# Low and high weight parts moved to GpSimd, later expert loads, and shorter small layers in an eight-core hybrid network

## Chip, cores and metric

The kernel runs on 8 cores of one Trainium2 chip as one launch. The time is device microseconds of the slowest core, the median of three runs.

## The reference

Eight layers on x of shape (4, 256, 256), each of the form x = x + layer(layernorm(x)): a Mamba-like mixer (48 heads of 64, state 128, convolution of 4 taps), an expert layer (16 routed experts of which 4 count, and a shared one of 512), a recurrent layer, the same expert layer again, block attention with decays, an expert layer with 8 experts of which 2 count, dilated attention, and that expert layer again.

```python
x = x + _L0_attn_a_ref(_layernorm(x), ...)   # mixer: z, xc, B, C, dt = split(xn @ in_proj.T)
x = x + _L0_ffn_ref(_layernorm(x), ...)      # 16 experts, 4 per token, and a shared one
x = x + _L0_attn_b_ref(_layernorm(x), ...)   # state = state * w + exp(-u * sigmoid(k)) * v
x = x + _L0_ffn_ref(_layernorm(x), ...)
x = x + _L1_attn_a_ref(_layernorm(x), ...)   # o = (q k' * decay) v, out = (u * rms(o)) @ W_out.T
x = x + _L1_ffn_ref(_layernorm(x), ...)      # 8 experts, 2 per token
x = x + _L1_attn_b_ref(_layernorm(x))        # softmax attention in segments of 64, stride 2
x = x + _L1_ffn_ref(_layernorm(x), ...)
```

## The kernel before

Two cores share one batch element. Each core computes layers 1 to 4 for all 256 tokens (two tiles of 128), and from layer 5 on only its own 128 tokens. The order of the work on each engine is written out by hand: one block for each of SyncE (SP, all transfers), GpSimd, ScalarE (act), VectorE (dve) and TensorE (pe), tied together by semaphores that count up. An engine that waits holds everything behind it in its block.

**The mixer** goes in 12 steps (`STEPS`): 6 groups of 8 heads, each with two tiles of tokens, so that step n is group n // 2, tile n % 2. Even steps also make the state at the tile's end. In each step TensorE (L1421 to L1452) computes two units of channels for the next group (`up`, L1323), the gate z (`project_z`, L1376), the mix M @ XTOK (L1434), transposes the gated result G of the step before (L1405), multiplies by the state (L1443; even steps also L1448), transposes the two new units (`to_tokens`, L1341) and multiplies the step before by the output weights (`project_out`, L1415). The channel and gate products are made in three passes with a high part of the weights (a cast to fp32r) and a low part (weight minus high part): WXH and WXL for channels, WZH and WZL for gates.

Who makes these parts: ScalarE casts WXH in each step (`channels_high`, L650) and WZH in each odd step (`gates_high`, L698, behind the exponential of the decays; in step 9 ahead of the convolution's tanh). VectorE subtracts WXL (L1017) between its transposed output (L973) and Y0 (L1022). GpSimd subtracts WZL (L504) as the last thing of an odd step. GpSimd's own list of a step (L492) is gate (Y L475 and G L480 of the step before), in even steps XS (L458), then XD (L448), in even steps H (L467). ScalarE ends a step with `decay_exp` (L635), `z_tanh` (L641), `tokens_out` (XTOK, L614) and `squares` (L648), the last two swapped in even steps. VectorE begins one with M (L999), whose two operands lie in SBUF.

SP's list (L364) issues for each step the decay rows (RBE), in turn channel weights WX or gate weights WZ with H0, output weights WO, and in steps 2 to 11 one pair of experts (WU2 and WD2, 768 KB) for the layer after; at n = 4 the constants of the later layers. Transfers of one queue land in the order of issue, more or less.

**Behind the mixer**: `mixer_out` (L1037) adds the result to X, `tile_statistics` and `tile_normalised` (L895, L899) normalise a tile, GpSimd computing the scale (L409, L410). The recurrent layer (from L1160) ends with a product KS, a scan over all 256 tokens (L1182), one product for each tile (L1558), an add to X (L1185) and the statistics. Layer 5 multiplies the masked scores for four row blocks one after the other (`attend`, L1606, L1612). `own_experts` (L1224, L1651) multiplies four of the eight experts by their shares ahead of the down product and sums them in one PSUM bank (L1678); the other four have a product each (L1673) and are added with a scale by VectorE (L1243). The dilated attention (from L1251) normalises two halves of 64 rows (L1258), transposes, and computes scores (L1696). Where TensorE would be idle, `keep_warm` (L1293) issues products of zeros, whose result nobody reads.

Of the kernel before, what the change touches and what calls it, by code (L numbers as in the profile page):

```python
# [14 lines left out]
FP32 = mybir.dt.float32  # L15
# [7 lines left out]
P = 128  # L23
D = 256
# [37 lines left out]
TAKEN = 3e38  # L62

# [17 lines left out]
def program(nc, x, consts, last_consts, rows, cols, wx, wz, wbcdt, wout, chan, state, inw, h0, small, w3, wo3, t3,  # L81
            wu2, wd2, wu6, bu6, wd6, wg6, bd6, w5, wo5, out):
    ctx = ExitStack()
    with ctx:
# [99 lines left out]
        XAL, XAT = (Y1[:, 1, n * P:n * P + P] for n in range(2, 4))  # L184
# [113 lines left out]
        def down6_bank(e):  # L298

            return PS[(3, 5, 6, 0)[e]][:, 0:D]  # L300
# [16 lines left out]
        def _(sp):  # L317
# [27 lines left out]

            sp.dma_start(X[:, :, :], x.rearrange("(t p) d -> p t d", p=P)).then_inc(x_loaded, 16)
# [17 lines left out]
            for n in range(2, STEPS + 1):  # L364
# [9 lines left out]
                if n < STEPS:  # L374
                    q = n - 2
                    two = slice(2 * q, 2 * q + 2)
                    sp.dma_start(WU2[:, two, :], wu2[:, two, :]).then_inc(w2_loaded[q // 2], 16)
                    sp.dma_start(WD2[:, two, :], wd2[:, two, :]).then_inc(w2_loaded[q // 2], 16)
                if n == 4:
# [8 lines left out]
                    sp.dma_start(SLOPE[:, :], rows[3 * NH + D:3 * NH + D + LH].partition_broadcast(P)).then_inc(small_loaded, 16)  # L388
            sp.dma_start(BU6[:, :], bu6).then_inc(last_loaded, 16)
# [13 lines left out]
        def _(pool):  # L403
# [176 lines left out]
        def _(act):  # L580
# [117 lines left out]
            def gates_high(g):  # L698

                act.wait_ge(wz_loaded[g % 2], 16 * (g // 2 + 1))  # L700
                act.wait_ge(z_in_psum, NT * g)
                act.copy(WZH[:, :, :], WZ[:, g % 2, :, :]).then_inc(wzh_ready, 1)  # L702

            for n in range(STEPS):
# [12 lines left out]
                if n + 1 == STEPS - NT:  # L717
                    gates_high(NG - 1)
# [9 lines left out]
                if c == NT - 1 and n + 1 < STEPS - NT:  # L728
                    gates_high((n + 1) // NT)
# [4 lines left out]
                for u in units if n else ():  # L734
                    tokens_out(u)
# [83 lines left out]
            act.activation(KS, KS, ACT.Exp, scale=T3[:, 1:2], bias=T3[:, 1:2]).then_inc(kexp_ready, 1)  # L819
            features_high(1)  # L820
# [22 lines left out]
            act.wait_ge(o5_in_psum, 4)  # L843
# [23 lines left out]
            act.copy(XAT, PS[6][:, 0:P]).then_inc(xat_ready, 1)  # L867
# [15 lines left out]
        def _(dve):  # L883
# [109 lines left out]
            for n in range(STEPS):  # L993
# [19 lines left out]
                following = group_units(n + 1)  # L1013
                if n and following:

                    dve.wait_ge(wxh_ready, n + 1)
                    dve.tensor_tensor(WXL[:, :, :], unit_weights(following[0]), WXH[:, :, :].bitcast(FP32), op=ALU.subtract).then_inc(wxl_ready, 1)  # L1017
# [170 lines left out]
            for t in range(NT):  # L1188
# [24 lines left out]
            dve.wait_ge(o5_in_psum, 4)  # L1213
# [10 lines left out]
            def own_experts(f):  # L1224
# [5 lines left out]
                chain.link(dve.tensor_scalar(CW[:, 0:E6 // 2, 0], LR[:, 0, 0:E6 // 2], 0.5, None, ALU.mult))  # L1230
# [560 lines left out]
```

## Time and profile before

| | |
|---|---|
| median of 3 runs | 309.11 us (308.64 to 310.38) |
| the profiled execution's own time | 308.57 us |
| its span (core 0, the slowest) | 306.8 us; the cores' spans go from 301.7 to 306.8 |
| busy in the span | PE 91%, DVE 74%, ACT 59%, POOL 60% |
| the mixer's steps on core 0 | from 24.7 (first M) to 131 us |
| granted TensorE clock (page, 40 slices) | 9 tenths or more in all but the second slice (5) |
| statistics of one tile (L896 and L897, at 198.15 us) | 0.43 + 0.18 us |
| last masked scores of layer 5 (L1206) | ready at 260.53 us |
| WXL by VectorE (L1017) | 8 times, 681 / 710 / 1211 ns (min, median, max) |

Times are microseconds from the first instruction of the core. A row of the order of time gives start, duration, engine, line, operation, output<-inputs, shape and count; a bracket behind it gives the idle time of the engine ahead of it, and what ended that. PE is TensorE's matmul, DVE VectorE, ACT ScalarE, POOL GpSimd. Matmuls overlap, so that their durations are longer than the distance from one start to the next.

### The profile page before, as it was taken

To read this page: it belongs to the slowest core of one execution; us is meant where nothing else is said; L and a number is where in the kernel's file an instruction comes from. 1 tells how busy PE (TensorE), PEld (TensorE's weight loads), DVE (VectorE), ACT (ScalarE), POOL (GpSimd) and SP (SyncE) were. 2 spreads that over 40 slices of the span, in tenths; PEclk is the share of its full clock that TensorE was granted. 3 is DMA by queue.
4 is the path that set the end of the run, shared out by engine and by line. 5 is a ranking of instruction groups with operands and counts; after the bars stand their busy time and mean duration, and the time that the engine had idled before them with its cause. 6 is when DMAs were issued, how large, how long until landed. Compare 5 with 4: busy or idle time off the path is not lost.

```text
span 306.8 us, 5565 instructions; the slowest of 8 cores (301.7 to 306.8 us)
## 1 busy us (share of the span) xinstructions
PE 279.7 (91%) x1820; PEld 229.1 (75%) x1828; DVE 227.7 (74%) x536; ACT 182.4 (59%) x493; POOL 185.3 (60%) x193
## 2 busy tenths in 40 slices
PE   5898989998999998969999996889999979999995
PEld 2786878766777786739899993479999968584573
DVE  3387999877999985955999986559999856246434
ACT  2399997976979887147798850256777513021120
POOL 3373589574794989248999998467999621101000
PEclk9599999999999999999999999999999999999999
DMA  6969999797867560009300000000000000000000
GB/s 111 260 231 203 212 315 204 186 291 275 285 208 260 195 240 4 0 2 319 126 2 3 0 3 0 1 0 2 0 3 3 0 0 2 0 2 0 0 2 18
DMA packets 11133, 30.46 MB, mean 99 GB/s; under 512 B 2232, under 2 KB 3168, under 8 KB 10720
## 3 DMA queue, kind: packets, MB, share of 16 engines
q1 hardware_dynamic: 11104, 30.10, 32.9%
q8 instruction: 15, 0.25, 0.3%
q14 instruction: 14, 0.11, 0.1%
HBM read 29.91 MB, written 0.18 MB: 98 GB/s over the span
## 4 chain that ended last, share of the span: by engine, by line
PE 42%; DVE 11%; ACT 5%; POOL 4%; issue 3%; POOLq 0%; ACTq 0%; DVEq 0%
PE BANKS L1497 5%; PE BANKS L1498 5%; PE BANKS L1499 5%; PE BANKS L1296 3%; PE BANKS L1656 3%; PE BANKS L1519 2%; PE BANKS L1520 2%; PE BANKS L1521 2%; PE BANKS L1311 2%; POOL rstd L410 1%; ACT RBE L629 1%; PE BANKS L1678 1%; PE BANKS L1415 1%; PE BANKS L1673 1%; DVE XD L1102 1%
## 5 line engine op out<-in xcount | busy, mean ns | idle before, releaser
L510 POOL TENSOR_TENSOR UL<-WU,UH 128x512 fp32r<-128x512 f32 x40 | 51.6, 1291 | 10.7 <-ACT UH L751 8.9
L1497 PE MATMUL BANKS<-XH,UH 128*128 128x256 f32 x152 | 43.0, 283 | 0.0
L1498 PE MATMUL BANKS<-XL,UH 128*128 128x256 f32 x152 | 42.6, 280 | 0.0
L1499 PE MATMUL BANKS<-XH,UL 128*128 128x256 f32 x152 | 42.6, 280 | 0.0
L516 POOL TENSOR_TENSOR DL<-WD,DH 128x256 fp32r<-128x256 f32 x40 | 29.6, 741 | 1.4 <-ACT DH L756 1.4
L629 ACT ACTIVATE RBE<-RBE,ncum 128x128 f32<-128x128 f32 x88 | 27.9, 393 | 2.1 <-DMA RBE<-cum_rows 2.1
L1499 PEld LDWEIGHTS BANKS<-XH,UL 128*128 128x128 f32 x152 | 28.8, 189 | 0.0
L1497 PEld LDWEIGHTS BANKS<-XH,UH 128*128 128x128 f32 x152 | 28.6, 188 | 0.0
L1498 PEld LDWEIGHTS BANKS<-XL,UH 128*128 128x128 f32 x152 | 28.6, 188 | 0.0
L1296 PE MATMUL BANKS<-zerob 128*128 128x512 bf16 x99 | 26.2, 395 | 1.7 <-DVE zerob L912 1.2
L1122 DVE SCALAR_TENSOR_TENSOR X<-BANKS,CW,X 128x256 f32<-128x256 f32 x64 | 27.7, 475 | 0.0
L409 POOL TENSOR_SCALAR rstd<-mv 128x1 f32<-128x1 f32 (+1 forms) x14 | 3.7, 266 | 35.7 <-DVE mv L892 25.1
L926 DVE SCALAR_TENSOR_TENSOR CV<-BANKS,CH,CV 128x256 f32<-128x256 f32 x60 | 24.7, 473 | 0.2
L1434 PEld LDWEIGHTS BANKS<-XTOK,M 128*128 128x128 f32 x192 | 23.1, 191 | 2.4 <-issue 1.0
L751 ACT CAST UH<-WU 128x512 fp32r<-128x512 f32 x40 | 24.4, 614 | 0.0
L1415 PE MATMUL BANKS<-WO,GTR 128*128 128x256 f32 x96 | 23.3, 385 | 1.0 <-issue 0.6
L1434 PE MATMUL BANKS<-XTOK,M 128*128 128x64 f32 x192 | 22.9, 272 | 0.7 <-DVE M L999 0.6
L1519 PE MATMUL BANKS<-DH,FH 128*128 128x256 f32 x76 | 21.6, 284 | 1.2 <-DVE FL L1113 1.2
L504 POOL TENSOR_TENSOR WZL<-WZ,WZH 128x1024 fp32r<-128x1024 f32 x5 | 11.9, 2380 | 17.2 <-ACT WZH L702 17.2
L1102 DVE SCALAR_TENSOR_TENSOR XD<-XD,BANKS 128x256 f32<-128x256 f32 x40 | 16.7, 419 | 7.2 <-ACT XD L773 4.2
L999 DVE TENSOR_TENSOR M<-RBE,GT 128x1024 f32<-128x1024 f32 x12 | 20.8, 1731 | 1.5 <-ACT RBE L635 1.5
L1520 PE MATMUL BANKS<-DL,FH 128*128 128x256 f32 x76 | 21.5, 283 | 0.0
(291 smaller groups left out, 774.7 us busy)
## 6 DMA issues: line engine op xcount, KB each, us to landing
RBE<-cum_rows SPq DMA_DIRECT2D x11, 512.0 KB, 6.9
WU<-in_wu SPq DMA_DIRECT2D x10, 512.0 KB, 9.6
WX<-in_wx SPq DMA_DIRECT2D x6, 512.0 KB, 9.3
WZ<-in_wz SPq DMA_DIRECT2D x6, 512.0 KB, 9.6
WO<-in_wout SPq DMA_DIRECT2D x6, 512.0 KB, 9.5
WD<-in_wd SPq DMA_DIRECT2D x10, 256.0 KB, 10.4
H<-in_h SPq DMA_DIRECT2D x6, 256.0 KB, 9.6
WX<-in_w SPq DMA_DIRECT2D x1, 1024.0 KB, 6.7
```

The source lines that it names most:

```text
L510: pool.tensor_tensor(UL[:, n % RING, :], WU2[:, n % N2, :], UH[:, n % RING, :].bitcast(FP32), op=ALU.subtract).then_inc(ul_ready, 1)
L516: pool.tensor_tensor(DL[:, n % DRING, :], WD2[:, n % N2, :], DH[:, n % DRING, :].bitcast(FP32), op=ALU.subtract).then_inc(dl_ready, 1)
L629: ins = act.activation(E[:, c, h, :], sums, ACT.Abs, bias=ncum[:, c, g * GH + h:g * GH + h + 1])
L1122: ins = dve.scalar_tensor_tensor(X[:, t, :], PS[4 + d % 4][:, t * D:t * D + D], CW[:, e, t:t + 1], X[:, t, :], ALU.mult, ALU.add)
L1296: pe.matmul(bank, zerob[:, 0:P], zerob[:, :], start=True, stop=True)
L1415: ins = pe.matmul(PS[7][:, c * D:c * D + D], GTR[:, c, k * P:k * P + P], WO[:, g % 2, k, :], start=False, stop=n == STEPS - 1 and k == GC ...
L1434: ins = pe.matmul(PS[2][:, of_head], M[:, c, h, :], XTOK[:, g % 2, c, of_head], start=True, stop=True)
L1497: pe.matmul(to, high, XH[:, k, :], start=k == 0, stop=False)
L1498: pe.matmul(to, high, XL[:, k, :], start=False, stop=False)
L1499: ins = pe.matmul(to, low, XH[:, k, :], start=False, stop=k == KD - 1)
L1519: pe.matmul(to, FH[:, s % 3, tokens], DH[:, s % DRING, :], start=first, stop=False, skip_group_check=True)
L1520: pe.matmul(to, FH[:, s % 3, tokens], DL[:, s % DRING, :], start=False, stop=False, skip_group_check=True)
```

## The change

The words of the change: "As the try with GpSimd's gate weight cast and later expert loads; the low parts of the channel weights by GpSimd behind its products of the step". In words, beginning with the steps:

- GpSimd subtracts WXL of the next step (`channels_low`) behind XD and H, and casts WZH itself ahead of WZL. VectorE's WXL and ScalarE's `gates_high` go.
- ScalarE reads XTOK ahead of the z tanh in odd steps.
- SP loads a pair of experts only in odd steps (five), the other five behind the loop.
- `mixer_out(1)` stands ahead of the first normalisation.
- Recurrent layer: TensorE adds the residual by a product with the identity, the scan is in two parts, the statistics read PSUM, ScalarE copies X; 9 filler products become 5.
- Layer 5: the four row blocks go in two pairs, whose products alternate.
- `own_experts`: only two experts (`SHARED6`) have their share multiplied in ahead; the other six are scaled and added by VectorE, four of them last.
- Dilated attention: one normalisation for all 128 rows, two transposes of 64 rows, one copy out; 14, 8 and 5 filler products become 12, 7 and 4.

```diff
@@ SP
+            def load_experts(q):
+                two = slice(2 * q, 2 * q + 2)
+                sp.dma_start(WU2[:, two, :], wu2[:, two, :]).then_inc(w2_loaded[q // 2], 16)
+                sp.dma_start(WD2[:, two, :], wd2[:, two, :]).then_inc(w2_loaded[q // 2], 16)
...
-                if n < STEPS:
-                    q = n - 2
...
+                if n % 2:
+                    load_experts(n // 2 - 1)
...
+            for q in range(N2 // 4, N2 // 2):
+                load_experts(q)
             sp.dma_start(BU6[:, :], bu6).then_inc(last_loaded, 16)
@@ GpSimd
+            def channels_low(n):
+                pool.wait_ge(wxh_ready, n)
+                pool.tensor_tensor(WXL[:, :, :], unit_weights(group_units(n)[0]), WXH[:, :, :].bitcast(FP32), op=ALU.subtract).then_inc(wxl_ready, 1)
...
                 if n and n % NT == 0:
                     left_of_state(n // NT)
+                if n and group_units(n + 1):
+                    channels_low(n + 1)
                 if n % NT == NT - 1 and n + 1 < STEPS:
                     g = (n + 1) // NT
+                    pool.wait_ge(wz_loaded[g % 2], 16 * (g // 2 + 1))
+                    pool.wait_ge(z_in_psum, NT * g)
+                    pool.tensor_copy(WZH[:, :, :], WZ[:, g % 2, :, :]).then_inc(wzh_ready, 1)
                     pool.wait_ge(wzh_ready, g)
@@ ScalarE
-                if n + 1 == STEPS - NT:
-                    gates_high(NG - 1)
...
                     decay_exp(n + 1)
-                if c == NT - 1 and n + 1 < STEPS - NT:
-                    gates_high((n + 1) // NT)
+                if c:
+                    for u in units:
+                        tokens_out(u)
                 if n:
                     z_tanh(n)
...
-                for u in units if n else ():
+                for u in units if n and not c else ():
                     tokens_out(u)
...
+            for t in range(NT):
+                act.wait_ge(out3_in_psum, t + 1)
+                act.wait_ge(stats_ready, norm_seen(4, t))
+                act.copy(X[:, t, :], PS[(2, 4)[t]][:, 0:D]).then_inc(residual_ready, 1)
@@ VectorE
-                following = group_units(n + 1)
-                if n and following:
-                    dve.wait_ge(wxh_ready, n + 1)
-                    dve.tensor_tensor(WXL[:, :, :], unit_weights(following[0]), ...).then_inc(wxl_ready, 1)
...
             tile_statistics(0, X[:, 0, :])
+            mixer_out(1)
             tile_normalised(1, 0, 0, X[:, 0, :])
-            mixer_out(1)
...
-            dve.tensor_tensor_scan(ST, T3[:, 0:1].to_broadcast([64, T]), KS, 0.0, ALU.mult, ALU.add).then_inc(states_ready, 1)
+            for t in range(NT):
+                tokens = slice(t * P, t * P + P)
+                dve.tensor_tensor_scan(ST[:, tokens], ..., KS[:, tokens], ST[:, P - 1:P] if t else 0.0,
+                                       ALU.mult, ALU.add).then_inc(states_ready, 1)
+                dve.wait_ge(states_ready, t + 1)
             for t in range(NT):
                 dve.wait_ge(out3_in_psum, t + 1)
-                dve.tensor_tensor(X[:, t, :], PS[(2, 4)[t]][:, 0:D], X[:, t, :], op=ALU.add).then_inc(residual_ready, 1)
+                tile_statistics(t, PS[(2, 4)[t]][:, 0:D])
+            for t in range(NT):
                 dve.wait_ge(residual_ready, NT * 2 + t + 1)
-                tile_statistics(t, X[:, t, :])
...
+                hidden_silu(0)
+                dve.wait_ge(silu6_ready, 2 * f + 1)
+                dve.wait_ge(shares_in_psum, f + 1)
+                dve.tensor_tensor(HF[:, 0:SHARED6, :], HF[:, 0:SHARED6, :], PS[4]..., op=ALU.mult).then_inc(gate6_ready, 1)
+                chain.link(add_down(2))
+                hidden_silu(1)
+                chain.link(add_down(3))
                 dve.wait_ge(out6_in_psum, f + 1)
+                chain.link(dve.scalar_tensor_tensor(XO, PS[2][:, 0:D], 0.5, XO, ALU.mult, ALU.add))
+                for e in range(4, E6 - 1):
+                    chain.link(add_down(e))
+                add_down(E6 - 1).then_inc(layer_done, 1)
@@ TensorE
+            for t in range(NT):
+                pe.matmul(PS[(2, 4)[t]][:, 0:D], ident, X[:, t, :], start=True, stop=False)
+            keep_warm(PS[3], 5)
...
-            for r in range(4):
-                attend(r)
+            attend((0, 1))
+            attend((2, 3))
...
-            keep_warm(PS[7], 14)
+            keep_warm(PS[7], 12)
```

## Rows read from the trace of the kernel before

**Rows 1.** Cores: us from first to last instruction, mean granted clock.

```profile
core 0: 306.8 us, clock 0.989
...
core 5: 305.6 us, clock 0.988
```

**Rows 2.** Steps of core 0: length, busy us (x), clock, DMA share, GB/s.

```profile
68.64:79.23 10.59, 8.89 (x53) 6.87 (x53) 7.89 (x16) 7.87 (x21) 4.46 (x4) 1.00 0.81 290
...
88.74:97.53 8.79, 8.37 (x54) 7.00 (x53) 8.01 (x16) 7.57 (x20) 4.80 (x4) 1.00 0.70 240
97.53:107.06 9.53, 9.25 (x55) 7.48 (x55) 9.39 (x15) 8.47 (x24) 8.96 (x7) 1.00 0.55 194
```

**Rows 3.** TensorE of core 0 in order of time, steps 8 and 9.

```profile
102.86 0.66 PE L1405 MATMUL BANKS<-K,G 128*128 128x128 f32 x4 [0.19 <-POOL G L480]
...
104.22 1.02 PE L1448 MATMUL BANKS<-XS,BN 128*128 128x512 f32 x2
...
105.52 1.89 PE L1415 MATMUL BANKS<-WO,GTR 128*128 128x256 f32 x8
107.06 0.47 PE L1334 MATMUL BANKS<-XH,WXH 128*128 128x256 f32 x1
...
113.54 1.89 PE L1415 MATMUL BANKS<-WO,GTR 128*128 128x256 f32 x8
```

**Rows 4.** GpSimd of core 0 in order of time, step 8.

```profile
96.79 2.38 POOL L504 TENSOR_TENSOR WZL<-WZ,WZH 128x1024 fp32r<-128x1024 f32 x1 [3.85 <-ACT WZH L702]
99.13 2.27 POOL L475 TENSOR_TENSOR Y<-Y 128x512 f32<-128x512 f32 x1
101.53 1.28 POOL L480 TENSOR_TENSOR G<-Y,SZ 128x512 f32<-128x512 f32 x1
...
103.78 1.05 POOL L448 TENSOR_TENSOR XD<-XTOK,ROW 128x512 f32<-128x512 f32 x1
104.78 1.50 POOL L467 TENSOR_TENSOR H<-H,eend 128x512 f32<-128x512 f32 x1
```

**Rows 5.** Waits of core 0 for transfers: us in total, times, longest.

```profile
ACT RBE L629 <- DMA RBE<-cum_rows: 2.1, 1, 2.1
ACT WXH L656 <- DMA WX<-in_wx: 1.8, 1, 1.8
```

**Rows 6.** Groups by form: busy us, mean ns, idle before.

```profile
L439 POOL TENSOR_TENSOR WXL<-WX,WXH 128x512 fp32r<-128x512 f32 x1 | 1.3, 1271 | 0.1
...
L434 POOL CAST WZH<-WZ 128x1024 fp32r<-128x1024 f32 x1 | 1.0, 1036 | 4.3 <-DMA WZ<-in_wz 4.3
```

**Rows 7.** VectorE of core 0 in order of time, step 8.

```profile
97.84 2.41 DVE L999 TENSOR_TENSOR M<-RBE,GT 128x1024 f32<-128x1024 f32 x1
```

**Rows 8.** Waits of core 5 for transfers: us in total, times, longest.

```profile
ACT RBE L629 <- DMA RBE<-cum_rows: 0.7, 1, 0.7
```

**Rows 9.** VectorE of core 0 in order of time, end of the mixer.

```profile
135.15 0.48 DVE L1040 SCALAR_TENSOR_TENSOR X<-BANKS,SS,X 128x256 f32<-128x256 f32 x1
```

**Rows 10.** Core 0 in order of time, recurrent layer.

```profile
196.22 0.68 DVE L1182 TENSOR_TENSOR_SCAN G<-T,G 64x256 f32<-64x256 f32 x1
...
197.69 0.42 DVE L1185 TENSOR_TENSOR X<-BANKS,X 128x256 f32<-128x256 f32 x1 [0.79 <-PE BANKS L1558]
...
200.93 0.41 DVE L901 TENSOR_SCALAR XN<-X,mv,rstd 128x256 f32<-128x256 f32 x1 [0.72 <-POOL rstd L410]
```

**Rows 11.** TensorE of core 0 in order of time, layer 5.

```profile
259.54 2.46 PE L1612 MATMUL BANKS<-WU,Y 128*32 128x128 f32 x32
```

**Rows 12.** Core 0 in order of time, from 269 us on.

```profile
281.45 1.89 PE L1296 MATMUL BANKS<-zerob 128*128 128x512 bf16 x8
...
283.27 0.64 PE L1696 MATMUL BANKS<-RBE,Y 128*32 128x256 f32 x8
...
296.88 1.06 PE L1667 MATMUL BANKS<-K,LR 128*128 128x128 f32 x8
...
300.93 2.04 DVE L1243 SCALAR_TENSOR_TENSOR H<-BANKS,CW,H 128x256 f32<-128x256 f32 x4
```

More of the change, by code:

```diff
@@ L62 @@
 TAKEN = 3e38
+SHARED6 = 2
 IDENT, TRI, FIRST_END = 0, 128, 256
@@ L183, in program @@
         XA = sb("XA", [P, 8, LD + 1])
-        XAL, XAT = (Y1[:, 1, n * P:n * P + P] for n in range(2, 4))
+        XAT = Y1[:, 1, 3 * P:4 * P]
         XE, E7 = decays[:, 0:8, :], HF[:, 0:2, :].rearrange("p a t -> p (a t)").rearrange("p (h t) -> p h t", h=8)
@@ L1554, in _ @@
             ins.then_inc(kv_in_psum, 1)
-            keep_warm(PS[3], 9)
-            pe.wait_ge(states_ready, 1)
             for t in range(NT):
-                pe.matmul(PS[(2, 4)[t]][:, 0:D], ST[:, t * P:t * P + P], WO3[:, :], start=True, stop=True).then_inc(out3_in_psum, 1)
+                pe.matmul(PS[(2, 4)[t]][:, 0:D], ident, X[:, t, :], start=True, stop=False)
+            keep_warm(PS[3], 5)
+            for t in range(NT):
+                pe.wait_ge(states_ready, t + 1)
+                pe.matmul(PS[(2, 4)[t]][:, 0:D], ST[:, t * P:t * P + P], WO3[:, :], start=False, stop=True).then_inc(out3_in_psum, 1)
             keep_warm(PS[3], 5)
@@ L1604, in scores, with attend @@
                           start=True, stop=True).then_inc(sc_in_psum, 1)
-            def attend(r):
-                pe.wait_ge(p_ready, r + 1)
+            def attend(pair):
+                pe.wait_ge(p_ready, pair[-1] + 1)
                 for g in range(2):
-                    o = PS[4][32 * r:32 * r + 32, g * P:g * P + P]
                     for j in range(2):
-                        ins = pe.matmul(o, V5[:, 8 * g + 2 * r + j, :], SCO[:, r, g, j, :], start=False, stop=j == 1, skip_group_check=True)
+                        for r in pair:
+                            ins = pe.matmul(PS[4][32 * r:32 * r + 32, g * P:g * P + P], V5[:, 8 * g + 2 * r + j, :], SCO[:, r, g, j, :],
+                                            start=False, stop=j == 1, skip_group_check=True)
                 ins.then_inc(o5_in_psum, 1)
@@ L1664, in own_experts, with down @@
                         pe.wait_ge(weights_ready, f + 1)
-                        for m in range(E6 // 2):
-                            ins = pe.matmul(PS[4][:, m * P:m * P + P], LR[:, 0, E6 // 2 + m:E6 // 2 + m + 1].to_broadcast([P, P]), ident, start=True, stop=True)
+                        for m in range(SHARED6):
+                            ins = pe.matmul(PS[4][:, m * P:m * P + P], LR[:, 0, m:m + 1].to_broadcast([P, P]), ident, start=True, stop=True)
                         ins.then_inc(shares_in_psum, 1)
                         pe.transpose(PS[7][0:8, 256:256 + P], LR[:, 0, 0:E6], ident).then_inc(scores_in_psum, 1)
+                def down(e):
+                    pe.matmul(down6_bank(e), HF[:, e, :], WD6[:, e, :], start=True, stop=True).then_inc(down6_in_psum, 1)
                 pe.wait_ge(silu6_ready, 2 * f + 1)
-                for e in range(E6 // 2):
-                    pe.matmul(down6_bank(e), HF[:, e, :], WD6[:, e, :], start=True, stop=True).then_inc(down6_in_psum, 1)
+                down(2)
+                down(3)
                 pe.wait_ge(scores_ready, f + 1)
@@ L1676, in own_experts @@
                 pe.wait_ge(gate6_ready, f + 1)
-                for e in range(E6 // 2, E6):
-                    ins = pe.matmul(PS[2][:, 0:D], HF[:, e, :], WD6[:, e, :], start=False, stop=e == E6 - 1)
+                for e in range(SHARED6):
+                    ins = pe.matmul(PS[2][:, 0:D], HF[:, e, :], WD6[:, e, :], start=False, stop=e == SHARED6 - 1)
                 ins.then_inc(out6_in_psum, 1)
+                pe.wait_ge(silu6_ready, 2 * f + 2)
+                for e in range(4, E6):
+                    down(e)
             upward_bias(0)
@@ L1686, in _ @@
             own_experts(0)
-            keep_warm(PS[7], 14)
+            keep_warm(PS[7], 12)
             pe.wait_ge(xal_ready, 1)
-            pe.transpose(PS[6][:, 0:P], XAL, ident).then_inc(xat_in_psum, 1)
-            keep_warm(PS[7], 8)
+            for par in range(2):
+                rows_ = slice(64 * par, 64 * par + 64)
+                ins = pe.transpose(PS[5 + par][:, 0:64], XNO[rows_, par * P:par * P + P], ident[rows_, rows_])
+            ins.then_inc(xat_in_psum, 1)
+            keep_warm(PS[7], 7)
             pe.wait_ge(xat_ready, 1)
```

49 lines of the change are left out of this document (20 added, 29 removed).

## The prediction

> **What bounds the kernel now.** I read the span and clock per core first, then the busy time by stage, then each engine's instructions in order of time. Core 0 is the slowest with 306.8 us [rows 1]; the profiled execution took 308.57 us, 1.77 more than its span and 0.54 under the median of 309.11. TensorE runs at the full granted clock in the steps and is busy nearly all of them [rows 2]: two steps (one pair, 88.74 to 107.06) take 8.79 + 9.53 = 18.3 us. What TensorE has to issue is less. An odd step without waits runs from its first channel product at 107.06 to its last output product at 113.54, and one such block takes 1.54 (105.52 to 107.06): 8.0 us. An even step has the state product more (0.86): 8.9. So 16.9 us a pair are work and 1.4 are small waits [rows 3]: for ScalarE's XTOK at the start of an even step, for the low gate weights, and for GpSimd's G (0.19 and latency). The reason for the last two is GpSimd: it idles 3.85 us until ScalarE has made WZH, subtracts WZL, and only then comes to Y and G [rows 4]. Core 0 has two waits of its own for transfers, 2.1 and 1.8 us [rows 5].
>
> Behind the mixer (from 131 us on) the two expert stages are TensorE at work without gaps and are not edited; the norms and small layers between are chains of short operations, where each removed piece counts in full.
>
> **Steps, what moves.** ScalarE loses WZH (1.0 us in each odd step) and does XTOK ahead of the z tanh. XTOK then starts as soon as the exponential is done, about 1.5 us earlier, and the wait at the even step's start goes. VectorE loses eight WXL, 0.68 to 1.21 each (table of the profile); it was busy 9.39 of the even step's 9.53 [rows 2] and is less so afterwards. GpSimd gains WXL, 1.27 each, and WZH, 1.04 in each odd step [rows 6]. Each queue that these pass: WXL stands behind XD (odd) or H (even) and waits for the high part that ScalarE makes early in the step; behind it stand only WZH and WZL, and then the next gate. TensorE's next channel products wait for WXL.
>
> GpSimd's pair now, from start to start: Y 1.40, G 1.23, XD 1.00 and WXL 1.23, twice: 9.7; XS and H 2.1; WZH and WZL 1.1 + 2.34 = 3.4; together 15.2 [rows 4, 6]. M on VectorE shares with it: M takes 2.41 beside WZL, and the Y behind it 2.27 where the equal product G takes 1.28 [rows 4, 7]. So every M that meets a busy GpSimd holds it 1.0, and a GpSimd that is always busy meets both: 17.2, with 0.2 for handing over, **17.4 us a pair**. That is over TensorE's 16.9, so GpSimd is the new bound of the steps, by a little; the last in line is WXL at the end of an even step and G after WZL. Four pairs (steps 1 to 8) gain 18.3 - 17.4 = 0.9 each: 3.6. In step 9 the high gate weights were cast while ScalarE waited for the convolution anyway, and now XTOK (0.55) stands ahead of the tanh; ScalarE's chain sets steps 10 and 11, so I charge 0.1. Net 3.5. Bounds: 16.9 (GpSimd hidden, 5.5 net) and 18.3 (nothing).
>
> The Trainium skill (GPSIMD Engine Reference, section 4.1 Engine selection) speaks against this move: it puts two-input elementwise work on VectorE and calls GpSimd about twice slower. By that, an estimate, WXL would cost 2 x 0.68 = 1.36 and the forecast would be some 0.7 us later.
>
> **Transfers.** By step 4 two expert pairs fewer are queued, 1.5 MB, by step 6 three (2.3 MB). At the 290 GB/s of the step in which core 0 waits for WX (68.64) [rows 2] these are 5 to 8 us of queue, more than the 2.1 and 1.8 that core 0 waited. I take both waits as gone. But the time is that of the slowest core: core 5 at 305.6, of which 0.7 is such a wait too, comes next [rows 1, 8]; 306.8 to 304.9 is **1.9**. Bounds 0 and 2.8. The five late pairs (3.8 MB) go out near 100 us and take about 13 us at that rate; the first of their weights is used beyond 140 us. That cover of 25 us makes them free; without it the expert stage would wait up to 13. The output weights of the last group stay ahead of them in SP's queue, and the later loads wait for the mixer's end as before.
>
> **Mixer end.** The second residual sum (0.48) moves from behind the first normalisation into VectorE's wait for GpSimd's scale [rows 9]: **0.45**.
>
> **Recurrent layer.** The residual enters PSUM by four identity matmuls in place of four of nine filler ones, at nothing: TensorE waits there for the scan. The scan (0.68) is split; the first half I put at 0.4 (bounds 0.34 and 0.68), so the first product and what follows comes 0.28 earlier. The add of 0.42 ahead of each tile's statistics goes, since they read PSUM: the first start at 197.4, two of 0.61 and the steps between end at 198.65 instead of 199.8. GpSimd's two scales, one after the other, give the second normalisation at 200.0 instead of 200.93 [rows 10]: **0.9** (bounds 0.5 and 1.3). ScalarE's copies of X (0.37 each) lie beside GpSimd's scales.
>
> **Attention.** The 32 products of 128x32 take 2.46 and go to one column block at a time; L1696, the same shape with alternating column blocks, starts eight of double width in a fraction of that (8 in 0.64 to the last end) [rows 11, 12]. Two blocks in turn would halve 2.2 us. The second pair waits for the last scores, 260.53 (table of the profile), which leaves 0.6 to 0.7; I take **0.6**, nearest to that row (bounds 0 and 0.85). The Trainium skill (TensorEngine Tiling (Array Packing), Key Properties) has different tiles load and multiply in parallel; with nothing else in the way the gain would be the full 0.85, the forecast 0.25 earlier.
>
> **Own experts and the last attention.** Two share broadcasts fewer save 0.45, half of L1667 from its start to the next (0.9; 1.06 to its last end), before TensorE's last part. Eight down products stay, but now five sums instead of one follow the shared ones at 0.51 each (the row of four takes 2.04), so VectorE gives 0.2 of it back: 0.25 each time. In the attention between them one normalisation on 128 rows replaces two on 64 (0.3), and the filler in front of L1696, which had TensorE until 283.27, loses one of 0.23; with the first 0.25 the scores come 0.67 earlier, and one filler less behind them gives 0.22. Together 0.67 + 0.22 + 0.25 = **1.15** [rows 12], bounds 0.3 and 1.8.
>
> **Sum.** 1.9 + 3.5 + 0.45 + 0.9 + 0.6 + 1.15 = 8.5. Against the profiled execution 300.1; against the median **300.6 us**.
>
> **Rivals.**
> - TensorE stays the bound in the steps, GpSimd's queue fits beneath it: pairs of 16.9, 2.0 less: 298.6. For it: before, it idles some 4 us a pair. Against: the sum of 17.2. Chance 0.14.
> - GpSimd takes the whole gain back: pairs stay at 18.3, because G and WXL are late together. 304.2. For it: the sum is within 1.1 of that. Chance 0.16.
> - The transfers still hold one core: the late loads leave the constants of step 4 where they are, and these are small pieces. 1.9 more: 302.5. Chance 0.12.
> - Slower than before: a busy GpSimd is also held by VectorE's sums that read PSUM and one SBUF tile (Y0, the silus, the state sum; six of 0.6 a pair), which now run beside its two-input products all the time. The pair is then 17.4 + 3.6 = 21.0, four of them 14.4 more: 315.0. It decides from a pair of 19.5 on (8.5 / 4 over 17.4). Against: XD keeps its 1.05 in the even step, where VectorE is nearly always busy [rows 2, 4]. Chance 0.03.
> - Fewer fillers let the clock fall. It is 1.00 in the stages, and it was so in every slice of the page but the first two. Were it half from 279 us on, TensorE's 20 us there would cost up to 20: 320. The Trainium skill (TensorE: Matmul & The Clock Gate, Part 1) says that activity is what holds the clock up. The gaps that the change opens are under 1 us. Chance 0.02.
> - It doesn't do what it says: column blocks don't overlap, VectorE's sums bind the experts' end, the scan halves cost as much as the whole. 1.6 less gain: 302.2. Chance 0.08.
>
> **Numbers.** The forecast has 0.45. The range leaves out the last of the slow ends and takes in 16.9 with a full attention gain and pairs of 18.3: 298.0 to 304.7. A measurement tells 0.5% (1.5 us) from no change. Faster than 307.6: all but the two slow cases and some of the pairs' case with waits left: 0.93. Same 0.03, slower 0.04.
>
> **What would show it.** Right: GpSimd busy over 90% of steps 3 to 8 with no idle before WZL; pairs of 17.4; no wait of ScalarE for a transfer; XTOK no longer releasing L1334's place; the second normalisation of layer 4 some 0.9 sooner after the tanh of KS; attention products in 1.8 or less. Wrong: pairs at 18 or more with TensorE waiting for WXL or G; idle of ScalarE before the weights of expert 8 or later; a granted clock under 1 behind 270 us.

## The result and the profile after

The changed kernel takes 299.51 us in the median, the kernel before 308.88 beside it on the same chip: a ratio of 0.9695 (95% interval 0.9609 to 0.9781). The profiled execution took 299.87. In several of the later runs some cores of most executions ran at a lower granted clock, so the experiments below are compared by the length of stages on the other cores of their profiled execution. Such a length repeats within about 0.05 from core to core, and within 0.1 for the long expert stages.

The page of the changed kernel, its first lines:

```profile
span 298.1 us, 5565 instructions; the slowest of 8 cores (293.7 to 298.1 us)
...
PE 276.5 (93%) x1817; PEld 227.5 (76%) x1817; DVE 220.8 (74%) x531; ACT 178.3 (60%) x490; POOL 199.7 (67%) x206
```

The slowest core went from 306.8 [rows 1] to 298.1, 8.7 less. Here is one pair of steps of core 1 (from one start of XS to the next, in two windows) and its end, read as in [rows 2]:

```profile
79.11:87.25 8.14, 8.14 (x48) 6.49 (x48) 7.44 (x13) 6.55 (x19) 8.01 (x8) 1.00 0.62 171
87.25:96.15 8.90, 8.90 (x62) 7.90 (x61) 7.81 (x16) 8.36 (x26) 8.69 (x6) 1.00 0.85 289
...
292.00:295.00 3.00, 2.15 (x10) 1.54 (x9) 2.32 (x5) 0.00 (x0) 0.00 (x0) 1.00 0.00 0
295.00:298.00 3.00, 0.00 (x0) 0.00 (x0) 0.04 (x1) 0.00 (x0) 0.00 (x0) 0.72 0.18 44
```

The pair is 17.04 here, 17.06 in the mean, where it was 18.3. The busy times of a line are those of TensorE's matmuls, its weight loads, VectorE, ScalarE and GpSimd; behind them stand the granted clock, the share of the transfers and GB/s. GpSimd is busy 16.70 of the pair and TensorE all of it. VectorE has 15.25, where the two steps of [rows 2] had 8.01 + 9.39 = 17.4. The clock is 1.00 in these stages and up to 295 us, and 0.72 only behind that, where TensorE has no work left.

GpSimd in order of time, through the same steps; it answers to [rows 4]:

```profile
73.11 2.38 POOL L518 TENSOR_TENSOR WZL<-WZ,WZH 128x1024 fp32r<-128x1024 f32 x1
75.45 2.29 POOL L480 TENSOR_TENSOR Y<-Y 128x512 f32<-128x512 f32 x1
77.87 1.28 POOL L485 TENSOR_TENSOR G<-Y,SZ 128x512 f32<-128x512 f32 x1
79.11 1.06 POOL L463 TENSOR_TENSOR XS<-XTOK,RBE 128x512 f32<-128x512 f32 x1
80.12 1.04 POOL L453 TENSOR_TENSOR XD<-XTOK,ROW 128x512 f32<-128x512 f32 x1
81.13 1.04 POOL L472 TENSOR_TENSOR H<-H,eend 128x512 f32<-128x512 f32 x1
82.13 1.27 POOL L497 TENSOR_TENSOR WXL<-WX,WXH 128x512 fp32r<-128x512 f32 x1
83.36 1.28 POOL L480 TENSOR_TENSOR Y<-Y 128x512 f32<-128x512 f32 x1
84.77 2.10 POOL L485 TENSOR_TENSOR G<-Y,SZ 128x512 f32<-128x512 f32 x1
...
89.05 1.04 POOL L516 CAST WZH<-WZ 128x1024 fp32r<-128x1024 f32 x1
```

No row has a wait in front of it, and the gaps between them are 0.13 at most: the 3.85 ahead of WZL [rows 4] are gone. Two of its products a pair are long, a Y of 2.29 and a G of 2.10 where the others take 1.28. VectorE's two M of these steps, in order of time, show why:

```profile
75.10 1.47 DVE L1010 TENSOR_TENSOR M<-RBE,GT 128x1024 f32<-128x1024 f32 x1
...
83.66 2.06 DVE L1010 TENSOR_TENSOR M<-RBE,GT 128x1024 f32<-128x1024 f32 x1
```

The first M has begun when Y starts at 75.45, and Y is the long one. The second M begins when the Y of 83.36 is already under way: this Y is short and M is longer. The G that starts at 84.77, before M has ended, takes 2.10.

Where the 7.3 us of core 1 went that no waiting for transfers explains (lengths between starts of the same operations, from both traces; core 1 waited for no transfer in the steps in either):

```
stage, from start to start                       before   changed
step 0 to step 8 (XS to XS)                       74.46     69.35
step 8 to the 2nd normalisation of layer 1        34.55     34.24
to the mix of layer 3 (experts)                   48.87     48.89
to the tanh of KS                                  8.59      8.22
to the 2nd normalisation of layer 4                6.20      5.82
to the start of layer 5 (experts)                 51.10     51.12
to the squares of the attention's output          10.05      9.72
to the input of the own experts                    5.58      5.57
to the statistics behind them                     11.27     11.17
to the last layer's statistics                    11.15     10.53
to the end                                        13.70     13.60
sum                                              275.52    268.23
```

Core 0 before took 21.1 for steps 4 to 6 instead of 18.3, by its two waits [rows 5], and its steps began at 25.51 where those of core 1 began at 26.80 in the changed kernel: 7.3 + 2.8 - 1.3 = 8.8, against 8.7 of the spans. The last term isn't the change's: the first XS of a core starts between 22.9 and 26.2 before and between 22.6 and 26.8 in the changed kernel, and core 1 is the slowest there because it starts last. From that XS to the end all eight cores agree within 0.2.

### The profile page after: what moved, and what is told of

Its sections match the earlier page's. It is cut to its first block, busy times and chain, and to the rows that moved or that the text cites. A ratio compares the mean times of both kernels' runs of the same rounds, so it can differ in the third digit from the quotient of the medians.

```text
span 298.1 us, 5565 instructions; the slowest of 8 cores (293.7 to 298.1 us)
## 1 busy us (share of the span) xinstructions
PE 276.5 (93%) x1817; PEld 227.5 (76%) x1817; DVE 220.8 (74%) x531; ACT 178.3 (60%) x490; POOL 199.7 (67%) x206
## 4 chain that ended last, share of the span: by engine, by line
PE 37%; DVE 14%; POOL 5%; issue 4%; ACT 2%; POOLq 0%; DVEq 0%; ACTq 0%
PE BANKS L1515 5%; PE BANKS L1516 5%; PE BANKS L1517 5%; PE BANKS L1677 3%; PE BANKS L1537 3%; PE BANKS L1538 2%; PE BANKS L1539 2%; PE BANKS L1329 2%; POOL rstd L415 2%; PE BANKS L1314 2%; DVE H L1248 1%; DVE XD L1108 1%; POOL RBE L535 1%; DVE bn L907 1%; DVE XN L912 1%
## 5 line engine op out<-in xcount | busy, mean ns | idle before, releaser
L1314 PE MATMUL BANKS<-zerob 128*128 128x512 bf16 x98 | 27.2, 405 | 1.2 <-DVE zerob L923 1.2
L1539 PE MATMUL BANKS<-DH,FL 128*128 128x256 f32 x76 | 21.5, 282 | 0.0
L1433 PEld LDWEIGHTS BANKS<-WO,GTR 128*128 128x128 f32 x96 | 17.4, 190 | 4.4 <-DVE GTR L984 1.7
```

The source lines that it names most:

```text
L1314: pe.matmul(bank, zerob[:, 0:P], zerob[:, :], start=True, stop=True)
L1433: ins = pe.matmul(PS[7][:, c * D:c * D + D], GTR[:, c, k * P:k * P + P], WO[:, g % 2, k, :], start=False, stop=n == STEPS - 1 and k == GC ...
```

## Experiments

All but one start from the changed kernel. An edit is shown against the kernel that it starts from.

### What the steps owe to which move

**WXL back on VectorE**, WZH and WZL kept on GpSimd:

```diff
-                if n and group_units(n + 1):
-                    channels_low(n + 1)
...
+                following = group_units(n + 1)
+                if n and following:
+                    dve.wait_ge(wxh_ready, n + 1)
+                    dve.tensor_tensor(WXL[:, :, :], unit_weights(following[0]), ...
```

> The changed kernel with the low channel weights (WXL) back on VectorE; GpSimd keeps WZH and WZL. Theory A (GpSimd's queue sets the pair of steps, now 17.06 with GpSimd busy 16.72 of it): GpSimd loses two products of 1.27, so its sum falls to 14.6 and TensorE's work takes over: a pair of 16.9, the kernel 0.6 faster (four pairs of 0.15). Theory B (VectorE sets it as soon as it has WXL again; it is busy 15.25 of a pair now, and 17.0 with two of 0.7 to 1.2): pairs of 17.3 to 17.7, the kernel 1 to 2.5 slower. Rival C (TensorE alone sets the pair already): 17.06 within 0.03.

Pairs of 18.25 on all eight cores from step 2 on, as long as before. One pair of core 6 by windows:

```profile
80.44:98.71 18.27, 17.78 (x108) 14.28 (x108) 18.07 (x30) 15.14 (x42) 14.13 (x12) 1.00 0.57 179
```

The third busy time is VectorE's: 18.07 of 18.27. GpSimd has 4.1 of slack. Theory B holds, and its size was too small: pairs of 17.3 to 17.7 were expected, and the kernel took 303.9 in its fastest execution, 4.4 more than the changed one where 1 to 2.5 were expected. This edit leaves the whole relief of ScalarE in place and yields 0.05 a pair. Two rows of core 6 in order of time show what fills VectorE:

```profile
90.99 2.36 POOL L516 TENSOR_TENSOR WZL<-WZ,WZH 128x1024 fp32r<-128x1024 f32 x1
91.62 2.27 DVE L1026 TENSOR_TENSOR WXL<-WX,WXH 128x512 fp32r<-128x512 f32 x1
```

WXL takes 0.68 elsewhere and 2.27 here, beside GpSimd's WZL. The pair's other WXL takes 0.95, and its two M 1.39 and 2.00, where an M takes 1.22 at the shortest. So by an estimate from these rows 2.8 of the 18.07 are time in which VectorE was held by GpSimd, and in the kernel before 1.9 of 17.4, by these rows of its core 0 and M's 2.41 [rows 7]:

```profile
104.17 1.21 DVE L1017 TENSOR_TENSOR WXL<-WX,WXH 128x512 fp32r<-128x512 f32 x1
...
107.69 1.40 DVE L999 TENSOR_TENSOR M<-RBE,GT 128x1024 f32<-128x1024 f32 x1
```

VectorE is full, but not with its own work alone. Whether WXL on VectorE would be free where it doesn't meet WZL wasn't tried.

**WXL alone moved**, ScalarE as before:

```diff
+                if n + 1 == STEPS - NT:
+                    gates_high(NG - 1)
...
-                if c:
-                    for u in units:
-                        tokens_out(u)
+                if c == NT - 1 and n + 1 < STEPS - NT:
+                    gates_high((n + 1) // NT)
                 if n:
                     z_tanh(n)
...
-                for u in units if n and not c else ():
+                for u in units if n else ():
...
-                    pool.tensor_copy(WZH[:, :, :], WZ[:, g % 2, :, :]).then_inc(wzh_ready, 1)
                     pool.wait_ge(wzh_ready, g)
```

> The changed kernel with ScalarE as before (the cast WZH on it, in its old places, and XTOK behind the gate's tanh); of the step only WXL is moved, to GpSimd. The run with WXL back on VectorE had pairs of 18.25. Theory E (taking WXL from VectorE is the whole gain, the order on ScalarE is worth nothing): pairs of 17.0 to 17.2. Theory F (the gain needs both: without WZH on GpSimd it idles until ScalarE has made it, and Y and G come late): pairs of 17.8 to 18.3. Steps 8 to 10, where the old places differ most: E and F both 15.6 to 16.0 instead of 16.27, if XTOK ahead of the tanh is what costs there.

Pairs of 18.39, just above what theory F gave; steps 8 to 10 took 15.72, as expected. GpSimd of core 2 in order of time:

```profile
90.12 1.27 POOL L497 TENSOR_TENSOR WXL<-WX,WXH 128x512 fp32r<-128x512 f32 x1
93.78 2.38 POOL L515 TENSOR_TENSOR WZL<-WZ,WZH 128x1024 fp32r<-128x1024 f32 x1 [2.39 <-ACT WZH L713]
96.11 2.28 POOL L480 TENSOR_TENSOR Y<-Y 128x512 f32<-128x512 f32 x1
```

It still stands 2.39 for ScalarE's WZH, and Y and G behind it are late. So the step had two limits at nearly one height: VectorE with WXL, as GpSimd's work holds it (18.25), and the path over WZH on ScalarE (18.39). Each move alone gains nothing, both together 1.25.

**XTOK behind the gate's tanh in every odd step**, WXL and WZH on GpSimd:

```diff
-                if c:
-                    for u in units:
-                        tokens_out(u)
                 if n:
                     z_tanh(n)
...
-                for u in units if n and not c else ():
+                for u in units if n else ():
```

> The changed kernel with XTOK behind the gate's tanh in every odd step, as before; WXL and WZH stay on GpSimd. It parts the two things that ScalarE was relieved of. Theory K (the cast WZH is what mattered, since GpSimd waited 2.4 for it with only WXL moved; GpSimd is still full): pairs of 17.06, at most 0.1 more. Theory L (TensorE's wait for XTOK at the start of the even step comes back, 0.8 to 1.1 a time when ScalarE had both): pairs of 17.5 to 18.2.

Pairs of 17.06 (17.03 to 17.08): theory K. Once WZH is off ScalarE, the order of XTOK is worth nothing.

**WZH back on ScalarE, behind XTOK in front of the tanh:**

```diff
                 if c:
                     for u in units:
                         tokens_out(u)
+                if c and n + 1 < STEPS:
+                    gates_high((n + 1) // NT)
...
-                    pool.tensor_copy(WZH[:, :, :], WZ[:, g % 2, :, :]).then_inc(wzh_ready, 1)
```

> The changed kernel with the cast WZH back on ScalarE, behind XTOK in every odd step. Theory A (GpSimd is full): its sum falls by 1.04, the pair goes to TensorE's 16.9, at least 0.1 less than 17.06, with idle of GpSimd of some 0.9 a pair. Rival C (TensorE sets the pair): 17.06 within 0.03. Rival D (ScalarE's 1.0 comes back in the path of the gate's tanh): pairs above 17.2.

Pairs of 18.91, rival D. This isn't a plain undoing of one move: the tanh has both in front of it. With WZH in front and XTOK behind, in the run with WXL alone moved, pairs were 18.39. So XTOK first was only affordable because WZH had left.

**Is GpSimd full?** XD made twice in steps 2, 4, 6 and 8:

```diff
+                for again in range(2 if n in (2, 4, 6, 8) else 1):
+                    if again:
+                        chain.link(last)
-                pool.tensor_tensor(heads(XD[:, c, :]), ...).then_inc(xd_ready, 1)
+                    last = pool.tensor_tensor(heads(XD[:, c, :]), ...)
+                last.then_inc(xd_ready, 1)
```

> The changed kernel in which GpSimd makes the product XD (1.04) twice in steps 2, 4, 6 and 8. Theory A (GpSimd is full, 16.72 busy of 17.06): each of these pairs takes 0.7 to 1.0 more, 17.8 to 18.1, and the steps are about 3.5 longer. Rival C (TensorE sets the pair and GpSimd has slack through its buffers): under 0.4 more a pair.

One pair of core 1 by windows:

```profile
80.12:98.28 18.16, 17.24 (x108) 14.40 (x107) 15.25 (x27) 14.91 (x44) 17.74 (x14) 1.00 0.74 226
```

Pairs of 18.17, 1.1 more for an operation of 1.04, a little above the 0.7 to 1.0 expected. GpSimd sets the pair: it waits for nothing in this run either, and all that follows in its list comes 1.1 later. TensorE is close beneath it: with no wait its work was 16.9 by [rows 3], and some cores of the runs below went at 16.87.

### Steps 9 to 11

**XTOK behind the tanh in step 9 alone:**

```diff
-                if c:
+                if c and n != 9:
                     for u in units:
                         tokens_out(u)
...
-                for u in units if n and not c else ():
+                for u in units if n and (n == 9 or not c) else ():
```

> The changed kernel with XTOK behind the gate's tanh in step 9 alone. If XTOK ahead of the tanh costs the 0.70 of steps 8 to 10, that stretch falls from 16.27 to about 15.6 and step 10's end does not lose it again: the stretch from step 8 to the mixer's end 0.5 to 0.7 shorter. Rival: the tap sums on VectorE (the convolution's tanh waited 1.2 for them) are late because GpSimd is; then 0.1 or less changes.

Steps 8 to 10 fell from 16.27 to 15.72, as the first theory says, but the next two steps to the second normalisation of layer 1 went from 17.97 to 18.46. Together 0.06 are gained, not 0.5 to 0.7, as the rival had it in size (0.1 or less); its reason, late tap sums, wasn't shown. What steps 8 and 9 gain, steps 10 and 11 lose again but for 0.06. The first theory fell.

### Transfers

**The later expert loads alone**, on the kernel before:

```diff
-                if n < STEPS:
-                    q = n - 2
...
+                if n % 2:
+                    load_experts(n // 2 - 1)
...
+            for q in range(N2 // 4, N2 // 2):
+                load_experts(q)
```

> The kernel before with nothing but the later expert loads. If the 2.75 that core 0 waited for transfers goes with the loads alone, core 0 is no longer than core 1 from step 4 on (a pair of 18.3 where core 0 had 21.1), pairs are 18.3 on all cores, and the kernel is 1.9 faster than before (some 307). Rival: the waits belong to the constants that stay in the queue; core 0 keeps a pair of about 21 and the time stays at 308.9.

**The old loads** in the changed kernel:

```diff
-                if n % 2:
-                    load_experts(n // 2 - 1)
+                if n < STEPS:
+                    load_experts(n - 2)
...
-            for q in range(N2 // 4, N2 // 2):
-                load_experts(q)
```

> The changed kernel with the expert loads in their old places. If the transfers that held cores before come from these loads, one to three of the eight cores show a step or pair 0.7 to 2.8 longer than the others in steps 0 to 6, and the slowest core is 1 to 3 longer than the fastest step sums; if not, all cores have pairs of 17.06 as in the changed kernel.

With the later loads alone, pairs from step 2 on are 18.3 on all eight cores, as expected. Whether the kernel is 1.9 faster with them alone stays open: of this run only the steps can be compared. Over all twelve traces with the later loads (96 cores) none has a longer stretch than its fellows' between steps 2 and 8. With the old loads five of 16 cores waited there for a transfer: core 0 before [rows 5], and four with the old loads back (0.4 to 1.3 for WX, two of them also 0.5 and 1.8 for RBE). Core 0 before lost 2.8 by it. With the old loads back no pair was more than 0.4 longer, where 0.7 to 2.8 were expected, and from step 0 to the end the four cores took only 0.2 to 1.1 longer than the changed kernel's. But steps 0 to 2 are another matter. Waits for transfers of core 4 of the run with XTOK last, which has the later loads:

```profile
ACT RBE L643 <- DMA RBE<-cum_rows: 3.1, 1, 3.1
...
PE BANKS L1326 <- DMA WX<-in_wx: 1.3, 1, 1.3
```

Its first two steps took 21.36 where others took 18.18. Before, cores 5, 6 and 7 were 0.8, 1.6 and 0.3 longer in this place; with the later loads it was one to three cores by 0.5 to 3.2 in ten of the twelve traces, and none in the profiled execution of the changed kernel. So the rival that transfers still hold a core holds for steps 0 to 2 and falls for the later ones.

### VectorE's stall in the recurrent layer

The table has an odd pair: the stage ahead of the tanh of KS, which the change doesn't touch, is 0.37 shorter, and the one behind it gains less than forecast. The changed kernel, core 1 in order of time:

```profile
184.35 0.41 DVE L912 TENSOR_SCALAR XN<-M,mv,rstd 128x256 f32<-128x256 f32 x1 [0.21 <-POOL rstd L415]
...
189.00 0.93 DVE L1190 TENSOR_TENSOR_SCAN G<-T,G 64x128 f32<-64x128 f32 x2
189.47 0.29 PEld L1578 LDWEIGHTS BANKS<-WO,G 64*128 64x128 f32 x2 [0.62 <-DVE G L1190]
...
190.65 0.43 DVE L907 BATCH_NORM_STATS2 bn<-BANKS 128x6 f32<-128x256 f32 x1 [0.72 <-PE BANKS L1578]
...
193.32 0.41 DVE L912 TENSOR_SCALAR XN<-X,mv,rstd 128x256 f32<-128x256 f32 x1 [0.53 <-POOL rstd L415]
```

From the start of the scan to the first statistics it takes 1.65. In the run with WXL back on VectorE the same place takes 1.27, and there VectorE idles 0.58 instead of 0.21 ahead of the first normalisation of layer 3, as it did before the change, here on core 1:

```profile
188.56 0.90 DVE L901 TENSOR_SCALAR XN<-M,mv,rstd 128x256 f32<-128x256 f32 x2 [0.58 <-POOL rstd L410]
```

The run with WXL back has eight instructions of VectorE more ahead of it. Eight one-column memsets at VectorE's start test it:

```diff
+            for i in range(8):
+                dve.memset(PAD[:, i:i + 1], 0.0)
```

> The changed kernel with eight one-column memsets more on VectorE at the start, where it waits for the input. VectorE stands still for some 0.4 ahead of the first statistics of layer 4 in the changed kernel, and ahead of the first normalisation of layer 3 in the kernel before and in the one with WXL back on VectorE, which has eight more of its instructions. Theory G (the stall sits at a count of VectorE's instructions): it moves to the first normalisation of layer 3; from the mix of layer 3 to the tanh of KS 8.58 instead of 8.22, and from that tanh to the second normalisation of layer 4 5.42 instead of 5.82. Rival H (it belongs to the operations or to what GpSimd does beside them): 8.22 and 5.82 stay.

From the mix to the tanh 8.59, and from there 5.43. Core 2 in order of time:

```profile
183.45 0.90 DVE L913 TENSOR_SCALAR XN<-M,mv,rstd 128x256 f32<-128x256 f32 x2 [0.58 <-POOL rstd L416]
...
189.37 0.43 DVE L908 BATCH_NORM_STATS2 bn<-BANKS 128x6 f32<-128x256 f32 x1 [0.34 <-PE BANKS L1581]
```

The stall moved with the count of instructions: theory G. Counted in the traces, waiting instructions included, 443 of VectorE's instructions lie ahead of the stall in the kernel before, in the changed kernel, in the run with WXL back and in this one. With four memsets it should fall into VectorE's 2 us of idle ahead of the product of KS. That was run together with an edit of the attention:

```diff
-            attend((0, 1))
-            attend((2, 3))
+            attend((0, 1, 2, 3))
```

> The changed kernel with two edits in stages that don't meet. First, four memsets more on VectorE at the start: if its stall sits at a count of its instructions, it now falls ahead of the product of KS, where VectorE waits 2 us for ScalarE anyway; from the mix of layer 3 to the tanh of KS 8.22, from there to the second normalisation of layer 4 5.42, together 0.37 less than in the changed kernel. If it costs wherever it falls, the sum stays at 14.04. Second, the attention's 32 products all in turn over the four column blocks, behind the last scores. The products take 0.065 each with two blocks in turn (32 in 2.11). Theory I (two blocks in turn already hide what can be hidden, a load and a product of 0.05 each remain): they take 1.6 to 2.0 and the squares of the output come 0.5 to 0.9 later. Theory J (four blocks overlap fourfold): 0.8 to 1.0, and the squares come 0 to 0.2 sooner.

8.22 and 5.43: both short, 0.38 less together, and the kernel took 298.80. The attention, TensorE of core 2 in order of time, and in the changed kernel, core 1:

```profile
251.95 1.08 PE L1635 MATMUL BANKS<-WU,Y 128*32 128x128 f32 x32 [0.97 <-DVE WU L1218]
```

```profile
252.00 2.11 PE L1632 MATMUL BANKS<-WU,Y 128*32 128x128 f32 x32
253.04 0.80 PEld L1632 LDWEIGHTS BANKS<-WU,Y 128*32 128x32 f32 x16 [0.24 <-DVE WU L1215]
```

All 32 with four blocks in turn take 1.08, 0.034 each. With two in turn the last 16 take from 253.04 to 254.11, 0.067 each; one block at a time took 0.077 [rows 11]. So theory J, a little above its 0.8 to 1.0: only with four blocks in turn do they get cheap; three weren't tried. Nothing is gained by it here (the squares come 0.03 later), since with two in turn half of the products had been done while VectorE made the last scores.

**The scan in one piece, and the own experts' order**, with four memsets; TensorE also makes the product of expert 4 ahead of the shared ones:

```diff
-                chain.link(add_down(2))
                 hidden_silu(1)
-                chain.link(add_down(3))
+                for e in range(2, 5):
+                    chain.link(add_down(e))
...
-            for t in range(NT):
-                tokens = slice(t * P, t * P + P)
-                dve.tensor_tensor_scan(ST[:, tokens], ...
+            dve.tensor_tensor_scan(ST, T3[:, 0:1].to_broadcast([64, T]), KS, 0.0, ALU.mult, ALU.add).then_inc(states_ready, 1)
```

> The changed kernel with two edits in stages that don't meet, and the four memsets. First, in the own experts VectorE makes the second silu ahead of the sums, and TensorE the down product of expert 4 ahead of the shared ones. If VectorE's chain of seven sums sets the end, its 0.59 of idle ahead of the shared sum goes and each of the two stages ends 0.2 to 0.35 sooner; if TensorE's products set it, nothing changes or it is up to 0.4 later. Second, the scan of the recurrence in one piece (0.68) in place of two halves of 0.46: with the halves the first product starts 0.47 behind the scan's start. If the first half is what gains, the second normalisation of layer 4 comes 0.2 to 0.28 later behind the tanh of KS than with the four memsets and the halves (5.42 expected there); if the halves give their gain back (0.25 more of scanning ahead of VectorE's statistics), within 0.05.

From the tanh of KS to the second normalisation 5.62 instead of 5.43: the halves gain 0.19. The own experts gain 0.08 each, not 0.2 to 0.35. On core 2 the idle ahead of the shared sum fell from 0.59 to 0.31, and VectorE gained 0.2 of idle ahead of the silu, for which it now waits:

```profile
265.15 0.69 DVE L1243 SCALAR_TENSOR_TENSOR RBE<-RBE,BANKS 128x512 f32<-128x512 f32 x1 [1.13 <-ACT RBE L869]
265.75 1.52 DVE L1247 SCALAR_TENSOR_TENSOR H<-BANKS,CW,H 128x256 f32<-128x256 f32 x3
...
267.58 0.42 DVE L1258 SCALAR_TENSOR_TENSOR H<-BANKS,H 128x256 f32<-128x256 f32 x1 [0.31 <-PE BANKS L1703]
268.04 1.52 DVE L1247 SCALAR_TENSOR_TENSOR H<-BANKS,CW,H 128x256 f32<-128x256 f32 x3
```

VectorE's seven sums are most of the way from there to the end, as the forecast said; but their order is worth little.

### All of it together

Four memsets, XTOK behind the tanh in step 9, and the own experts' new order:

```diff
+            for i in range(4):
+                dve.memset(PAD[:, i:i + 1], 0.0)
...
+                if c and n != 9:
...
+                for e in range(2, 5):
+                    chain.link(add_down(e))
```

> The changed kernel with what gained in the runs: four memsets more on VectorE at the start (its stall falls into a wait: 0.37), XTOK behind the gate's tanh in step 9 (0.06), the second silu and the down product of expert 4 first in the own experts (two of 0.08). If they add up, the time from step 0 to the end is 267.6 on every core where the changed kernel has 268.2, and the kernel 298.9, 0.6 under the changed one and 10 under the one before (ratio 0.967). If one is hidden behind another, 267.8 to 268.2.

267.6 from step 0 to the end on cores 4 to 7, against 268.2: the parts add up. The four executions that can be compared took 298.36, 298.40, 299.12 and 299.56. Their middle, 298.8, is below the changed kernel's 299.51 by less than executions differ, so that it is faster rests on the stage lengths. By these it is the fastest version run.

## Why the prediction came out as it did

The forecast was 300.6 with a range of 298.0 to 304.7; 299.5 was measured. The sum of 8.5 met 8.7, but in part by luck: the steps with the mixer's end brought 1.4 more than forecast, and the other terms together 1.2 less.

- **Steps, 3.5 forecast.** That GpSimd becomes the bound was right: no idle, and an operation added to it is paid in full. The pair of 17.4 was mis-sized: 17.06. The 0.2 for handing over don't exist, and the two M held GpSimd by 1.01 and 0.82 instead of 1.0 each, by its rows from 75.45 to 84.77 and the start behind them (86.83): Y 2.42 to the next start where the other took 1.41, G 2.06 where the other took 1.24. Four pairs gained 1.25 to 1.33 each, 5.1 in all, where 3.6 was forecast. What was wrong is the reason for the 18.3. The forecast named GpSimd's wait for WZH, with XTOK as the other wait that would go. That wait is one of two limits (18.39 with WXL moved). The other is VectorE, which holds the pair at 18.25 with WZH moved and WXL back; the forecast had VectorE's 9.39 of 9.53 and gave it no part in the 18.3. The order of XTOK is worth nothing, and only WXL and WZH moved together gain.
- **The Trainium skill on this move** (GPSIMD Engine Reference, section 4.1 Engine selection) would have WXL at twice VectorE's time, 1.36 by an estimate. It took 1.27 to 1.28 on GpSimd, as [rows 6] had it. The rule is near in size and yet speaks against a move that pays: the time on the fuller engine is what counts. The Y of 2.29 and the G of 2.10, held by M, agree with what the Trainium skill says of the port pair that the two engines share (SBUF — State Buffer, section SBUF: two separate sides), that the one that comes second waits for the whole instruction of the other: long are those that start beside an M already begun. The WXL of 2.27 behind an already begun WZL agrees too, with the parts changed over.
- **Step 9, -0.1 forecast**: -0.2 (34.55 to 34.24, less the 0.5 of the mixer's end). XTOK's order is 0.06 of it; the rest stays open.
- **Mixer end, 0.45**: from the scale to the second normalisation 2.51 before and 1.99 after, 0.5.
- **Recurrent layer, 0.9**: 0.75, with the stage ahead. The first half of the scan starts its product after 0.47, not 0.4, and brings 0.19, not 0.28. The stall of 0.38 lay on the path before and after, in different places.
- **Attention, 0.6**: 0.33. What failed here is the row it leaned on. The eight products of L1696 [rows 12] go over four column blocks in turn, those of the change over two, and two in turn are hardly cheaper than one. The rule of the Trainium skill (TensorEngine Tiling (Array Packing), Key Properties), by which different tiles load and multiply side by side, agrees with the run of four (1.08) and not with two (0.067 each).
- **Own experts and last attention, 1.15**: 0.83. The middle, with the dilated attention, came as forecast (0.62 for 0.64, from 11.15 and 10.53). The first and the last stage gained 0.10 each instead of 0.25: so of TensorE's saving of 0.45 not 0.2 but 0.35 was given back. VectorE's sums stand at the end there, and their order is worth 0.08 of it.
- **Transfers, 1.9**: 8.7 - 7.3 = 1.4 in these two executions, which is 2.8 of waits gone less 1.3 of a later start; that start is chance, and so is how near 1.4 lies to 1.9. The waits of core 0 past step 2 went for good. Those of steps 0 to 2 did not, though none showed in the profiled execution. The rival was half right, and 0.12 was low for it.
- The two slow rivals didn't come: VectorE's sums from PSUM (0.68) and XD (1.04) kept their times beside each other, and the clock of core 1 stayed at 1.00 from the first XS until TensorE's work was done at 294 us.

## What to carry to other kernels

When the bound engine shows small waits with two releasers, several engines are at one height, and a move off one of them gains nothing until the other is relieved too; read each engine's busy share of the period (VectorE's 17.4 of 18.3 was near enough) before naming the one cause. Then compare the same operation's durations within the period: where WXL takes 0.68 and 2.27, a good part of a full engine's busy time is another engine's. Before you scale a row to a new case, ask what else in it differs, here four column blocks where the change had two. A stage that gains or loses a few tenths without an edit may hold a stall that goes by instruction count, and it can be moved into a wait.

## Unexpected of the hardware

VectorE stood still for 0.38 at a fixed count of its instructions, 443 in its trace: ahead of the first normalisation of layer 3 before and with eight more instructions, ahead of the statistics of layer 4 in the changed kernel, and unseen with four more, where it falls into a wait. Which part of the chip does it wasn't tried. The Trainium skill (Runtime: NRT & Kernel Launch, section Instruction fetch mechanics) says that instructions come in blocks of 256 and that crossing into the next is mostly hidden. If this is such a crossing, which no run here shows, it wasn't hidden here and cost 0.38.

A full GpSimd has more than one rhythm. After a long wait in steps 0 to 2, or with old loads, some cores went on with pairs of 16.87 instead of 17.06: there it is G that M holds in both steps (2.10 twice), and never Y (1.28 and 1.31). They lost more again than they had gained: steps 8 to 10 took 16.9 to 17.4 on them where others took 16.27 (16.34 against 15.72 with XTOK behind the tanh in step 9).
